# Pairwise products of feature fields: four buffers of four fields in place of two of eight

### Which function is being tuned?

```python
def _L0_rec_ref(inputs):
    F, D = (NUM_FIELDS, EMB_DIM)          # 32, 64
    x = inputs.reshape(-1, F, D)
    B = x.shape[0]
    xt = jnp.transpose(x, (0, 2, 1))
    had = jnp.einsum('bhd,bmd->bhmd', xt, xt)
    had = had.reshape(B, F, D, D)
    iu, ju = jnp.triu_indices(D, k=1)
    V = had[:, :, iu, ju]
    return V.reshape(B, -1)
```

### Which lines change?

Only the sizes change. There are four products buffers of four fields each, in place of two of eight; together they hold as many bytes. A full unit is four fields, so a partition's stored piece is 32256 bytes in place of 64512. There are 129 units in place of 65, with 17 instructions each on VectorE and on GpSimd. The two engines wait, ahead of unit c, for the store of unit c - 4. The first tile's units are 2, 2 and seven times 4 fields.

```diff
-BUFFERS = 2
+BUFFERS = 4
 DOUBLED = 2
-GROUP = 8
+GROUP = 4
 PAD = 8
 DOUBLED_PAD = 32
-FIRST_GROUPS = (2, 6, 8, 8, 8)
+FIRST_GROUPS = (2, 2, 4, 4, 4, 4, 4, 4, 4)
```

### What does the profiler show before the change?

One profiled execution on the slowest core, in us unless ns is written; L12 is line 12 of the kernel. 1 busy time (PEld: TensorE's weight loads), 2 busy tenths in 40 slices (PEclk: granted clock), 3 DMA queues, 4 the chain that ended last, 5 costly groups with the idle time before them and its releaser, 6 DMA issues.

```text
span 1272.0 us, 2471 instructions
## 1 busy us (share of the span) xinstructions
DVE 895.8 (70%) x1107; ACT 32.2 (3%) x34; POOL 730.9 (57%) x1110
## 2 busy tenths in 40 slices
DVE  6766858768586675866866866866866866866862
ACT  1000000000000000000000000000000000000000
POOL 6564746647466473655655654655655654755651
DMA  9999999999999999999999999999999999999998
GB/s 381 448 425 437 432 441 424 438 433 428 419 430 430 439 422 423 428 424 446 428 424 444 430 424 422 448 428 422 449 426 424 448 426 425 448 424 426 449 422 365
DMA packets 11684, 545.43 MB, mean 429 GB/s; under 512 B 1296, under 2 KB 1296, under 8 KB 1296
## 3 DMA queue, kind: packets, MB, share of 16 engines
q1 hardware_dynamic: 9360, 528.49, 96.2%
q10 hardware_dynamic: 2304, 16.78, 3.2%
HBM read 16.78 MB, written 528.48 MB: 429 GB/s over the span
## 4 chain that ended last, share of the span: by engine, by line
DMA 62%; DVE 36%; ACTq 0%; issue 0%; ACT 0%; DVEq 0%
DMA out_dram<-products 62%; DVE products L129 36%; ACTq L94 0%; ACT even_twice L101 0%; ACT even_twice L100 0%; DVEq L68 0%; ACT warm L107 0%; ACT L107 0%; DVEq L138 0%
## 5 line engine op out<-in xcount | busy, mean ns | idle before, releaser
L129 DVE TENSOR_TENSOR products<-even_twice,even_odd 128x976 f32<-128x976 f32 (+18 forms) x1105 | 895.7, 887 | 351.0 <-DMA out_dram<-products 342.5
L154 POOL TENSOR_TENSOR products<-even_odd 128x112 f32<-128x112 f32 (+17 forms) x1105 | 730.5, 707 | 513.7 <-DMA out_dram<-products 508.8
L100 ACT COPY even_twice<-even_odd 128x992 f32<-128x992 f32 x16 | 15.8, 988 | 1058.8 <-DVE products L129 1058.8
L101 ACT COPY even_twice<-even_odd 128x1024 f32<-128x1024 f32 x16 | 16.1, 1009 | 0.0
L107 ACT ACT_TABLE_LOAD x1 | 1.3, 1283 | 6.0 <-issue 6.0
L132 DVE MEMSET even_twice<- 128x32 f32 x2 | 0.1, 85 | 0.8 <-PEq L197 0.8
L156 POOL MEMSET even_odd<- 128x80 f32 x1 | 0.2, 165 | 0.3 <-POOLq L197 0.3
L197 POOL MEMSET const-float32-0.0<- 128x1 f32 x1 | 0.1, 98 | 0.2 <-issue 0.2
L107 ACT COPY warm<-even_odd 128x8 f32<-128x8 f32 x1 | 0.2, 197 | 0.0
L197 POOL MEMSET const-uint8-127<- 128x1 uint8 x1 | 0.1, 102 | 0.0
L197 POOL MEMSET const-bfloat16-1.0<- 128x1 bf16 x1 | 0.1, 101 | 0.0
## 6 DMA issues: line engine op xcount, KB each, us to landing
out_dram<-products SPq DMA_DIRECT2D x63, 8064.0 KB, 24.0
even_odd<-x_dram ACTq DMA_DIRECT2D x16, 1024.0 KB, 25.4
out_dram<-products SPq DMA_DIRECT2D x1, 6048.0 KB, 21.3
out_dram<-products SPq DMA_DIRECT2D x1, 2016.0 KB, 12.7
```

Of the source, the lines that this page charges most:

```text
L100: nc.scalar.copy(twice[:, :, 0:D - 1], even[:, :, 1:D]).then_inc(even_doubled, 1)
L101: nc.scalar.copy(twice[:, :, D - 1:W], even).then_inc(even_doubled, 1)
L129: return nc.vector.tensor_tensor(place(buffer, k, i, m), first, second, MULT)
L154: return nc.gpsimd.tensor_tensor(place(buffer, k, i, m), first, second, MULT)
```

### How long did it take before?

| | before |
|---|---|
| median of 3 runs | 1273.18 us (1271.27 to 1275.37) |
| profiled execution, own time | 1273.87 us |
| profiled execution, span | 1272.0 us |
| VectorE busy | 895.8 us, 70% |
| GpSimd busy | 730.9 us, 57% |
| ScalarE busy | 32.2 us, 3% |
| moved by DMA | 545.43 MB, mean 429 GB/s |

### Did it help?

The edit cost 0.7% of the run time.

The kernel after takes 1281.96 us in the median of 6 runs (1281.82 to 1282.15), against 1273.18 us before (6 runs, 1271.27 to 1275.37). The ratio is 1.007, with a 95% interval of 1.0058 to 1.0081: slower by 8.8 us.

The account below looks back on a forecast made before the run. The prediction took the DMA engines to bound the kernel before and after. It summed 1273.2 us, plus 8.4 for added packets, minus 1.5 at the end, to 1280 us, with a range of 1268 to 1298 us.

Parts of the forecast that it names:

- VectorE and GpSimd aren't on the path that sets the end: Multiply units: computing ahead only removes idle time; four fields take 7.5 and 6.8 us, under 9.5 us for half a store.
- The fixed time of a packet: DMA queues: about 15 ns per packet; 9216 more packets on 16 engines add 8.4 us, 5 to 12 by rounding.
- two rounded shares of the span: DMA queues before: stores hold 96.2% of 16 engines' span for 9360 packets, loads 3.2% for 2304 packets.
- the two equations: Store and load queues, solved for a part per packet and one per byte: about 15 ns and 27.5 bytes per ns.
- The deeper queue brings nothing: Store queue: the next store is already issued about 5 us before the running one lands, so it isn't empty between them.
- The smaller last store gives back 1.5 us: Kernel's end: the last 72 us at share 0.94 hold some 4 us, part perhaps regained; 1.5 us subtracted in the sum.
- The forecast's other side: Stores: fixed part hidden under the transfer, finer stores smooth the tail, about 1270 us; chance of within 0.3% 0.30, faster 0.15.

### Why the prediction came out right, though three of its steps were wrong

The prediction was 1280 us, slower, and 1281.96 us were measured. It got there by adding 8.4 us for packets and nothing for instructions, and taking off 1.5 us for the end. That the sum came out near is luck: the finer stores by themselves cost 3.0 us, the added instructions by themselves 6.3 us, and the end gave nothing back.

**The main cause of the 8.8 us is the doubled number of instructions, not the finer stores.** With the multiplies alone cut into passes of four fields, and stores and buffers as before, the kernel took 1278.65 us against 1272.39 us, 6.3 us of the loss. With the stores alone cut in two it took 1275.39 us, 3.0 us of it. With both, still in two buffers, it took 1281.25 us, all of it (+8.9 us).

**"VectorE and GpSimd aren't on the path that sets the end": true of their time, and the step that failed.** Their units of four fields took 7.59 and 6.9 us (predicted 7.5 and 6.8), under the 9.66 us of a store, and both waited for a store at every unit. But their instructions reach into the stores. When TensorE, otherwise idle, ran 2210 semaphore instructions beside the unchanged kernel, that kernel lost 6.4 us; with 8840 the last store landed 25.8 us later. In these traces the packets of one of the sixteen DMA engines are longer by 3.2 to 3.7 ns, in the mean, for each instruction that any engine executes. A store has landed only when its slowest engine has. Before the change that was another engine, which had fallen behind during the loads and at instruction fetches; its packets were otherwise unhindered, and it ended 1.5 us after the lengthened one. With the added instructions of either kind the lengthened engine became the slowest: stores of eight fields, 19.10 us apart before, were then 19.26 and 19.27 us apart. The change added 2305 instructions; at 3.5 ns they are 8.1 us on that engine, and less the 1.5 us that it was ahead 6.6 us, an estimate close to the 6.3 and 6.4 us measured for 2176 and 2210 instructions. With 2.8 us for the added stores (below) it makes 9.4 us, where 8.8 were measured.

**The fixed time of a packet: there is one, but its size was wrong.** The prediction solved it from two rounded shares of the span and got 15 ns, 8.4 us in all (576 packets an engine at 15 ns are 8.6 us, and the two equations give 27.2 bytes a ns, where it wrote 27.5). The unhindered packets, 2380 ns for 64512 bytes and 1194 ns for 32256, give 8 ns, and as an engine's packets overlap by 3 to 4 ns, about 5 ns of these count: two unhindered stores of four fields took an engine 19.061 us, one of eight 19.018 us. For 64 added stores that is 2.8 us; the stores cut in two cost 3.0 us (1.9 to 4.3 us by its interval). The shares gave 15 ns because packets of either kind were hindered by 9 ns each in the mean (stores 2389 ns in place of 2380, loads 318 in place of 309), which the two equations count as fixed time.

**The deeper queue brings nothing: right.** The DMA engines were at a share of 1.00 before and are after. With the same stores and instructions in two buffers the kernel lost 8.9 us, in four 8.8 us.

**"The smaller last store gives back 1.5 us": wrong.** The end became less even: the last engine ended 12.2 us behind the first, in place of 3.5 us. With up to three stores queued, the fifteen others no longer wait for the slowest at each unit; they run ahead and then idle at the end. The time is the slowest engine's in both cases.

**The forecast's other side**, that the fixed time is hidden under the transfer and the time is 1270 us, is ruled out by the 3.0 us of the stores cut in two, and by the 30.0 us that rows of eight pieces with no more stores than before cost (1302.36 us).

What carries the 3.5 ns per instruction is open. It isn't the fetching of instructions: TensorE's 2210 instructions added eight fetch packets of 7.6 us in all, and none of them fell on the lengthened engine where its packets could be followed, from 915 us to the end. It isn't the data of the multiplies, since TensorE's touched none. All instructions that were added signal a semaphore, and all are recorded by the profiler, so the signals and the records are both candidates; instructions without a signal, or runs without a trace, weren't tried. So no run here shows that the cost is there in a kernel that isn't traced.

The Trainium skill says in NOTIFIC — Programmer's Manual, The programming model, that the 16-byte record of an event is written over AXI into a ring in DRAM or HBM; no run here shows whether these writes are the cause.

### What carries over to other kernels?

Where a kernel is bound by DMA, count two things besides bytes: packets (here 8 ns each on its engine, 0.3% of a 64512-byte packet, 2.6% of an 8064-byte one, of which 3 to 4 ns overlap with the next) and instructions, also those of engines that are off the path (here, with the profiler on, about 3.5 ns each on one DMA engine, which all stores waited for once it had become the slowest). Look for the engine that ends last: a mean share of 1.00 says that the engines are full, not that they are even. Running further ahead than the queue needs can't shorten a store, and splitting work more finely for it has a price.

### What did the runs show of the hardware?

- A DMA packet took 8 ns beside its bytes, from 8064 to 64512 bytes (305, 601, 1194, 2380 ns), and a semaphore packet 9 ns. An engine's next packet began 3 to 4 ns before the last one ended. The bytes move at 27.2 a ns. The Trainium skill, DMA: Bandwidth & Descriptors, Where 436 GB/s comes from, puts the limit of the sixteen ports at 435.2 GB/s. A sixteenth of it, an estimate from that figure, is 27.2 GB/s for one engine; the trace agrees, with 27.2 bytes a ns in a packet and 434 GB/s in the middle of the run.
- Instructions of any engine lengthened the packets of one DMA engine by 3.2 to 3.7 ns each in the mean, in seven traced kernels with 1.94 to 8.26 instructions a us. Its packets took 2395 ns in place of 2380 before, and 2452 ns with 8840 added instructions of TensorE.
- An instruction fetch delayed the DMA engine that carried it by more than its own time: in the kernel before, on one of the two engines that carried fetches of 309 ns each, a store packet beside each of them was longer by some 350 ns from 180 us on.
- The sixteen engines ended a kernel's last store 2.7 to 4.6 us apart with two buffers and 12.2 us apart with four.
- TensorE, always behind with its 8840 semaphore instructions, needed about 155 ns for each (1369 us for all).
